# Layer norms of two attention stages moved from VectorE to ScalarE, and a zero fill moved to another queue

**Profile.** How to read it: one execution, slowest core, us unless ns; L and a number is a source line. 1 busy time by engine, 2 the same in 40 slices (tenths; PEclk the granted TensorE clock), 3 DMA queues, 4 the chain that set the end, 5 groups by cost and what they waited for, 6 DMA issues and landing times.

```text
span 3024.0 us, 38557 instructions
## 1 busy us (share of the span) xinstructions
PE 2684.7 (89%) x14740; PEld 1687.1 (56%) x14740; DVE 1456.6 (48%) x3277; ACT 1086.4 (36%) x1599; POOL 973.4 (32%) x620
## 2 busy tenths in 40 slices
PE   6677899999999999982899999947899999899997
PEld 3333455555555555542788888825444444367886
DVE  3454555555565556541212222126676767535555
ACT  2343344434444444430112212113276767541111
POOL 5656355555555555564000000032112212110001
PEclk8797999999999999995899999969799999979999
DMA  2200100000000000002445444210000000000000
GB/s 102 79 12 32 34 11 31 11 11 16 25 14 13 11 17 11 6 1 103 187 150 184 155 165 177 105 45 15 23 16 16 27 16 13 9 12 27 21 22 30
DMA packets 58872, 147.87 MB, mean 49 GB/s; under 512 B 18889, under 2 KB 37473, under 8 KB 51905
## 3 DMA queue, kind: packets, MB, share of 16 engines
q1 hardware_dynamic: 52000, 122.72, 11.7%
q0 software_dynamic: 4528, 14.95, 1.4%
q10 hardware_dynamic: 2160, 7.74, 0.7%
HBM read 126.50 MB, written 18.74 MB: 48 GB/s over the span
## 4 chain that ended last, share of the span: by engine, by line
PE 39%; ACT 5%; DVE 4%; issue 3%; POOL 1%; DMA 0%; POOLq 0%; ACTq 0%; DVEq 0%
PE PS L1379 11%; PE PS L1923 6%; PE PS L1390 5%; PE PS L1911 4%; ACT y_P L1097 3%; PE PS L1025 3%; PE PS L1008 2%; PE PS L1042 2%; DVE y_Mx L1148 1%; PE PS L1054 1%; PE PS L1072 1%; PE PS L1710 1%; PE PS L1065 1%; DVE st L110 1%; POOL l_ga L1854 1%
## 5 line engine op out<-in xcount | busy, mean ns | idle before, releaser
L855 POOL TENSOR_TENSOR x_A<-x_A,x_P 128x1024 f32<-128x1024 f32 x192 | 453.9, 2364 | 222.3 <-ACT x_P L742 208.4
L787 DVE CUSTOM_DVE_ANT_0 x_junk<-PS,x_mb 128x512 bf16<-128x512 f32 x512 | 331.0, 685 | 334.3 <-PE PS L667 333.7
L1148 DVE TENSOR_REDUCE y_Mx<-PS 128x1 f32<-128x512 f32 x512 | 326.1, 684 | 125.0 <-PE PS L1042 123.4
L742 ACT ACTIVATE x_P<-PS,x_kb 128x1024 f32<-128x1024 f32 x256 | 271.7, 1112 | 227.3 <-PE PS L639 225.4
L1379 PE MATMUL PS<-m_xt,m_w 128*128 128x256 f32 x1472 | 324.9, 381 | 20.5 <-issue 18.8
L1379 PEld LDWEIGHTS PS<-m_xt,m_w 128*128 128x128 f32 x1472 | 278.6, 191 | 63.1 <-issue 24.6
L1097 ACT ACTIVATE y_P<-PS 128x1024 f32<-128x1024 f32 x256 | 248.5, 1024 | 128.7 <-PE PS L1025 127.3
L652 PE MATMUL PS<-x_P,x_V 128*64 128x512 f32 x1024 | 246.1, 602 | 0.0
L635 PE MATMUL PS<-x_Q,x_K 64*128 64x512 f32 x1536 | 230.2, 404 | 0.0
L1546 DVE SCALAR_TENSOR_TENSOR m_h<-PS,m_fb,m_g 128x256 f32<-128x256 f32 x184 | 88.9, 484 | 264.8 <-ACT m_g L1458 264.8
L1923 PE MATMUL PS<-n_xp,n_wp 128*128 128x512 f32 x816 | 211.0, 408 | 4.3 <-POOL n_wp L2039 4.3
(11 more groups left out here) (287 smaller groups left out, 3962.8 us busy)
## 6 DMA issues: line engine op xcount, KB each, us to landing
m_w<-in_m_w SPq DMA_DIRECT2D x23, 2048.0 KB, 8.0
m_v<-in_m_w SPq DMA_DIRECT2D x23, 1024.0 KB, 10.0
x_w<-in_x_w SPq DMA_DIRECT2D x32, 384.0 KB, 3.0
xs<-zt POOLq DMA_DIRECT2D x16, 368.0 KB, 6.6
m_xb<-xs SPq DMA_DIRECT2D x23, 256.0 KB, 2.9
ys<-m_yb SPq DMA_DIRECT2D x23, 256.0 KB, 2.2
n_wg<-in_n_w SPq DMA_DIRECT2D x17, 256.0 KB, 2.8
x_cT<-in_ctxT SPq DMA_DIRECT2D x4, 1024.0 KB, 5.2
```

The costliest lines, as they stand in the source:

```text
L742: act.e.activation(Pt[gt % 6][:], PS[:, 2 * i:2 * i + 2, :], ACT.Exp, bias=kb[u // 8 % 2][:, kt:kt + 1], scale=scale).then_inc(s["exp"], 1)
L787: dve.e.tensor_tensor_reduce(junk[j % 2][:], ring.bank("max", v, j), mb[b % 2][:, half * 512:half * 512 + 512], 1.0, -3e38, ALU.add, ALU.m ...
L855: pool.e.tensor_tensor(A[u % 2][:], Pt[(gt - 1) % 6][:] if kt == 1 else A[u % 2][:], Pt[gt % 6][:], ALU.add).then_inc(s["add"], 1)
L1148: dve.e.tensor_reduce(Mx[v % 2][:, h, qt, half:half + 1], ring.bank("max", v, j), AX.X, ALU.max).then_inc(s["red"], 1)
```

**Starting point.**

- time, median of 3 runs: 3024.7 us (3022.34 to 3026.4)
- the profiled execution, and its span: 3025.77 us, 3024.0 us
- busy in the span: TensorE 2684.7 us (89%), VectorE 1456.6 (48%), ScalarE 1086.4 (36%), GpSimd 973.4 (32%)
- 0 to 75 us: TensorE busy 45.90 us, VectorE 29.00, ScalarE 21.59, GpSimd 39.01; granted clock 0.84
- 75 to 150 us: TensorE busy 47.67 us, VectorE 32.84, ScalarE 26.31, GpSimd 45.71; granted clock 0.80
- 150 to 300 us: TensorE busy 115.66 us, VectorE 77.65, ScalarE 60.97, GpSimd 92.78; granted clock 0.85
- 300 to 1280 us, four stretches: TensorE busy 96.9 to 99.4% of each; granted clock 0.98 to 1.00
- GpSimd issues the 16 zero fills: at 73.10 us, 8.85 us; a median of 6.6 us to landing

**Task.**

```python
def _layernorm(x, axis=-1, eps=1e-05):
    m = jnp.mean(x, axis=axis, keepdims=True)
    v = jnp.var(x, axis=axis, keepdims=True)
    return (x - m) / jnp.sqrt(v + eps)

# x: (4, 512, 256) float32
x = _layernorm(x + _L0_attn_ref(x, ...))    # 8 heads; norms x first: (x - mu) * rsqrt(var + eps) * gamma + beta
x = _layernorm(x + _L0_xattn_ref(x, ctx_1024, ...))    # 16 heads, 1024 keys
x = _layernorm(x + _L0_ffn_ref(x, ...))
x = _layernorm(x + _L1_attn_ref(x, ...))
x = _layernorm(x + _L1_xattn_ref(ctx_1024, ctx_1024, x, ...))
x = _layernorm(x + _L1_ffn_ref(x, ...))
```

**Patch.** ScalarE does the norms j = 0 to 11 (`act_norm`), as one Identity with scale rstd and bias shift; GpSimd works out shift = -mean * rstd. The statistics of norm j wait for the rstd of norm j - 1, since ScalarE's norm no longer reads `mv`. In `once` the steps of the input norms 2 and 3 come in three slots (statistics, norm, transposes) where they came in two. The residual add in cross-attention waits for the norm before it. The zero fills are issued by the SP queue after the loads of `x`, and their memset comes before the windows. The norms of the later stages stay as they were.

```diff
@@ -97,15 +97,17 @@
         st6 = sbuf(ctx, "st6", [P, 4, 6])
         mv = sbuf(ctx, "mv", [P, 4, 2])
         rstd = sbuf(ctx, "rstd", [P, 4])
+        shift = sbuf(ctx, "shift", [P, 4])
         ex = sbuf(ctx, "ex", [P, 2, NT])
         g = sems("g", "ident ex half x0 x1 x2 x3 past clean xz")
-        ln = sems("ln", "st ag eps rstd nrm tp xt")
+        ln = sems("ln", "st ag eps neg pow rstd nrm tp xt")
 
         def wide(v, n):
             return v.unsqueeze(2).broadcast_to([P, v.shape[1], n])
 
 
         def dve_stats(dve, j, b):
+            dve.wait_ge(ln["rstd"], j)
             for i in range(4):
                 dve.e.bn_stats(st6[:, i, :], x[:, 4 * b + i, :]).then_inc(ln["st"], 1)
             for i in range(4):
@@ -116,9 +118,25 @@
             pool.wait_ge(ln["ag"], 4 * j + 4)
             pool.wait_ge(ln["nrm"], 4 * j)
             pool.e.tensor_scalar(rstd[:], mv[:, :, 1], LN_EPS, None, ALU.add).then_inc(ln["eps"], 1)
+            if j < 12:
+                pool.e.tensor_scalar(shift[:], mv[:, :, 0], -1.0, None, ALU.mult).then_inc(ln["neg"], 1)
             pool.wait_ge(ln["eps"], j + 1)
             pool.wait_ge(g["ex"], 1)
-            pool.e.tensor_tensor(rstd[:], rstd[:], ex[:, 0, 0:4], ALU.pow).then_inc(ln["rstd"], 1)
+            if j < 12:
+                pool.e.tensor_tensor(rstd[:], rstd[:], ex[:, 0, 0:4], ALU.pow).then_inc(ln["pow"], 1)
+                pool.wait_ge(ln["neg"], j + 1)
+                pool.wait_ge(ln["pow"], j + 1)
+                pool.e.tensor_tensor(shift[:], shift[:], rstd[:], ALU.mult).then_inc(ln["rstd"], 1)
+            else:
+                pool.e.tensor_tensor(rstd[:], rstd[:], ex[:, 0, 0:4], ALU.pow).then_inc(ln["rstd"], 1)
+
+        def act_norm(act, j, b, dst=None):
+
+            act.wait_ge(ln["rstd"], j + 1)
+            for i in range(4):
+                t = 4 * b + i
+                act.e.activation(x[:, t, :] if dst is None else dst(t), x[:, t, :], ACT.Identity, bias=shift[:, i:i + 1],
+                                 scale=rstd[:, i:i + 1]).then_inc(ln["nrm"], 1)
 
         def dve_norm(dve, j, b, dst=None):
             dve.wait_ge(ln["ag"], 4 * j + 4)
@@ -209,9 +227,9 @@
                 3: [("tp", -3, 1), ("turn", 1, 0), ("max", 2, 0), ("pv", 0, 3), ("max", 2, 1), ("rec", -1, 0), ("ot", -2, 2),
                     ("ot", -2, 3)],
             }
-            once = {(0, 0): [("v", 0, 0), ("tp0", 1, 0), ("tp0", 1, 1)], (0, 1): [("v", 1, 0)], (0, 3): [("zeros", 0, 0), ("prefetch", 0, 0)],
-                    (1, 1): [("st0", 2, 0), ("nr0", 2, 0)], (1, 2): [("tp0", 2, 0), ("tp0", 2, 1)],
-                    (2, 2): [("st0", 3, 0), ("nr0", 3, 0)], (2, 3): [("tp0", 3, 0), ("tp0", 3, 1)]}
+            once = {(0, 0): [("v", 0, 0), ("tp0", 1, 0), ("tp0", 1, 1)], (0, 1): [("v", 1, 0)], (0, 3): [("prefetch", 0, 0)],
+                    (1, 1): [("st0", 2, 0)], (1, 2): [("nr0", 2, 0)], (1, 3): [("tp0", 2, 0), ("tp0", 2, 1)],
+                    (2, 2): [("st0", 3, 0)], (2, 3): [("nr0", 3, 0)], (3, 0): [("tp0", 3, 0), ("tp0", 3, 1)]}
             first = ([("st0", 0, 0), ("nr0", 0, 0), ("tp0", 0, 0), ("tp0", 0, 1), ("k", 0, 0), ("q", 0, 0), ("sums", 0, 0)]
                      + [("max", 0, j) for j in range(4)] + [("k", 1, 0)] + [("max", 0, j) for j in range(4, 8)]
                      + [("turn", 0, 0), ("q", 1, 0), ("max", 1, 0), ("max", 1, 1), ("st0", 1, 0), ("nr0", 1, 0)])
@@ -391,6 +409,12 @@
                             act.e.activation(E[v % 2][1][:], ring.bank("den", v, j), ACT.Copy).then_inc(s["dev"], 1)
                         elif name == "tp":
                             act_turn(act, 4 + b, b, j, ring.bank("tp", 4 + b, j))
+                        elif name == "nr":
+                            act_norm(act, 4 + b, b)
+                        elif name == "nr0":
+                            act.wait_ge(g[f"x{v}"], 16)
+                            act.wait_ge(ln["tp"], 2 * (v - 1))
+                            act_norm(act, v, v, lambda t: xh[:, t % 8, :])
                         elif name == "tp0":
                             act.wait_ge(s["qk"], 48)
                             act_turn(act, v, v, j, ring.bank("tp", v, j), cols)
@@ -423,14 +447,9 @@
                         elif name == "st":
                             dve.wait_ge(s["res"], 16 * (b + 1))
                             dve_stats(dve, 4 + b, b)
-                        elif name == "nr":
-                            dve_norm(dve, 4 + b, b)
                         elif name == "st0":
                             dve.wait_ge(g[f"x{v}"], 16)
                             dve_stats(dve, v, v)
-                        elif name == "nr0":
-                            dve.wait_ge(ln["tp"], 2 * (v - 1))
-                            dve_norm(dve, v, v, lambda t: xh[:, t % 8, :])
 
             def pool_prog(pool):
                 pool.e.memset(ex[:, 0, :], -0.5).then_inc(g["ex"], 1)
@@ -439,6 +458,7 @@
                     pool.e.memset(Mq[i][:], 0.0).then_inc(s["pad"], 1)
                 pool.e.memset(oner[:].bitcast(F32), 1.0).then_inc(s["one"], 1)
                 pool.e.memset(onef[:], 1.0).then_inc(s["one"], 1)
+                pool.e.memset(zt[:], 0.0).then_inc(s["zt"], 1)
                 for u, t in windows():
                     gt = u * T + t - 1
                     if 0 < gt < n * T and gt % T > 0:
@@ -474,13 +494,6 @@
                                 pool.wait_ge(s["sum"], 2 * (i - 1))
                                 pool.e.tensor_tensor(wvs[:], wvi[:, :, :, 0] if i == 1 else wvs[:], wvi[:, :, :, i], ALU.add).then_inc(s["sum"], 1)
                                 pool.e.tensor_tensor(bvs[:], bvi[:, :, 0] if i == 1 else bvs[:], bvi[:, :, i], ALU.add).then_inc(s["sum"], 1)
-                        elif name == "zeros":
-                            pool.e.memset(zt[:], 0.0).then_inc(s["zt"], 1)
-                            pool.wait_ge(s["zt"], 1)
-                            xsz = xs.rearrange("(p r) d -> p (r d)", p=P)
-                            zn = zt.shape[1]
-                            for q in range(16):
-                                pool.e.dma_start(xsz[:, q * zn:(q + 1) * zn], zt[:]).then_inc(g["xz"], 16)
 
             def sp_prog(sp):
                 for b in range(NB):
@@ -488,6 +501,11 @@
                                    a["x"].rearrange("(t p) d -> p t d", p=P)[:, 4 * b:4 * b + 4, :]).then_inc(g[f"x{b}"], 16)
                     if b == 0:
                         sp.e.dma_start(ident[:], a["ident"]).then_inc(g["ident"], 16)
+                sp.wait_ge(s["zt"], 1)
+                xsz = xs.rearrange("(p r) d -> p (r d)", p=P)
+                zn = zt.shape[1]
+                for q in range(16):
+                    sp.e.dma_start(xsz[:, q * zn:(q + 1) * zn], zt[:]).then_inc(g["xz"], 16)
                 for u, t in windows():
                     for name, v, j in side(u, t):
                         if name == "den" and v < n - 1:
@@ -769,6 +787,10 @@
                             act_turn(act, 8 + v // 8, v // 8, j, ring.bank("tp", 8 + v // 8, j))
                         elif name == "atp":
                             act_turn(act, 7, 3, j, ring.bank("tp", 7, j))
+                        elif name == "nr":
+                            act_norm(act, 8 + v // 8, v // 8)
+                        elif name == "anr":
+                            act_norm(act, 7, 3)
 
             def adds(gt):
 
@@ -807,6 +829,7 @@
                             xv = x[:, 4 * b + 2 * j:4 * b + 2 * j + 2, :]
                             dve.wait_ge(s["ob"], 2 * (v // 2) + j + 1)
                             dve.wait_ge(s["res"], 2 * (v // 2) + j - 1)
+                            dve.wait_ge(ln["nrm"], 4 * (b + 5))
                             dve.e.tensor_tensor(xv, ring.bank("wo", v, j).rearrange("p (t d) -> p t d", t=2), xv, ALU.add).then_inc(s["res"], 1)
                         elif name == "ind":
                             dve.wait_ge(xw[f"c{b % 2}"], 16 * (b // 2 + 1))
@@ -824,8 +847,6 @@
                         elif name == "st":
                             dve.wait_ge(s["res"], 8 * (b + 1))
                             dve_stats(dve, 8 + b, b)
-                        elif name == "nr":
-                            dve_norm(dve, 8 + b, b)
                         elif name == "arec":
                             dve.wait_ge(s["adc"], 16)
                             dve.e.reciprocal(ax["C"][:], ax["C"][:]).then_inc(s["arec"], 1)
@@ -835,8 +856,6 @@
                         elif name == "ast":
                             dve.wait_ge(s["ares"], 16)
                             dve_stats(dve, 7, 3)
-                        elif name == "anr":
-                            dve_norm(dve, 7, 3)
 
             def pool_prog(pool):
                 begin(pool)
```

**Effect.** The edit saved 1.2% of the run time.

| | before | after |
|---|---|---|
| time, medians of 4 runs each | 3023.52 us (3019.97 to 3026.4) | 2985.21 us (2984.15 to 2990.56) |
| ratio after / before | | 0.9877, 95% interval 0.9860 to 0.9894 |
| span of the profiled execution | 3024.0 us | 2984.0 us |

A forecast was written before the change was run, and what follows sets the result against it. Bound by TensorE waiting for VectorE in self-attention and a nearly full TensorE in cross-attention. Gains of 7.5, 5, 5, 5 and 5 (27.5 us), less 3, 2 and 1, net about 21, cut to 18: 3007 us, between 2994 and 3019.

The forecast's parts named there:

- VectorE's norms hold up TensorE in self-attention: Self-attention: norms sit in the chain where TensorE waits for VectorE; taking them off gives 7.5, 5 and 5 us.
- 5 us of clock: Self-attention: 5 us gained for the TensorE clock that the shorter stalls no longer cost.
- Four matmuls of 3.78 us: Self-attention, first norm: after TensorE stood 8.88 us, four 512-column matmuls took 3.78 us instead of 1.98, read as half speed.
- cross-attention, where TensorE is nearly full: First cross-attention: only TensorE's 7.7 us of waits for the merged row maxima can go; 5 us counted.
- the forecast of 18: Whole kernel: 18 us gained, from a net of about 21 us with some lost to other waits.
- the start would lose about 3 us: Start: ScalarE must finish batch 1's norm before the first exponential, which started at 44.85 us; about 3 us later.
- the two more GpSimd operations of each norm: Start and end of cross-attention: the shift adds two small GpSimd operations to each norm, about 2 us lost together.
- the zeros on the queues: First loads: the zeros share the DMA queues with these loads, which have slack; 1 us lost.
- 3 of the 21 us: Same slots: of net about 21 us gained, some is lost to other waits, leaving 18.
- GpSimd gets rid of the zeros: Self-attention: the zeros leave GpSimd; no gain of its own was given.
- The other side: Zeros ahead of the weights and ScalarE waiting for rstd cost more than the norms give: 3034 us; slower 0.05.

**Why the time fell further than forecast.**

The main cause: VectorE's norms were stretched while GpSimd worked beside them, mostly on its adds, from 0.41 us a tile to as much as 2.56. A stretched set of four delayed the row maxima that TensorE waits for, and mostly left TensorE at half speed for some microseconds. The change moved these norms to ScalarE, where four tiles take 2.06 us beside the same adds. What shows it is the norm left on VectorE, in its old places and with the zeros where they were, but in a form with a sum for each partition (and without the scaling by rstd): no tile took over 0.54 us. At the end of cross-attention this kernel was 40.1 us ahead of the one before, the change 40.7; the whole took 2990.81 us against 3021.66, ratio 0.9911 (0.9885 to 0.9936; the change 0.9877). With the scaling put back as a second pass in the same form, cross-attention took 972.3 us, against 987.5 before and 971.0 with the change; that kernel as a whole was slower than before (3042.85 us), since it loses 26.6 us behind this stage, where it does two passes for each norm too. That those later norms are the whole of this loss is not shown.

The Trainium skill has the cause on the page "SBUF — State Buffer", section "Who interferes with whom": a `tensor_scalar` in a mode that uses both of VectorE's ports shares a pair with GpSimd, whichever comes first holds it for its whole instruction, and the form that writes out its accumulator is not concerned. The traces agree in the times: one add is 2.36 us, the worst tile of a norm 2.56, and the accumulator form stays at 0.54. Which mode a norm ran in, no row shows.

Point by point:

- **That VectorE's norms hold up TensorE in self-attention**, by about 7.5, 5 and 5 us at three norms and 5 us of clock, 22.5 in all: right, and a little small. The same exponential behind each of these norms, followed in both traces, comes earlier by another 9.9, 8.8 and 6.3 us, and all of self-attention, behind the late start, gives 28.4 us. One sign was misread. Four matmuls of 3.78 us were given as the half speed behind TensorE's wait of 8.88 us; they come over 16 us behind it, and in between TensorE had its full clock (0.99 from 102 to 112 us). Right behind the wait the score matmuls took 1.65 us where they take 0.97 at full speed.
- **That cross-attention, where TensorE is nearly full, could give only TensorE's waits for the row maxima, 7.7 us, of which 5 were counted**: this is the step that failed. The mechanism was there, its size was not: the stage gave 16.5 us, and the 11.5 us more are over half of the 22 by which the traces' 40.0 us beat the forecast of 18. Each of three norms cost 2.6 us of waiting, which the list of waits shows, and then up to about 3 us at the clock's lower level, which it doesn't: before the change six score matmuls took 1.65 us behind such a norm and 0.97 at the same place after it, and the granted clock in the 30 us around each norm was 0.89, 0.89 and 0.94, after it 1.00. A fourth norm, early in the stage, gave 1.5 us. The forecast counted the clock in self-attention and forgot it here. With this stage's norms alone back on VectorE the kernel took 2999.75 us, 14.5 more than the change, and the stage 12.7 more. The difference to 16.5 lies within what executions with these norms on VectorE differ by: the stage took 983.6, 985.9 and 987.5 us in three such traces, with equal waits but more or less time at the lower clock behind them, and 970.9 to 971.0 in three without.
- **That the start would lose about 3 us, since ScalarE does batch 1's norm ahead of the first exponential, the two more GpSimd operations of each norm 2 and the zeros on the queues 1**: the first exponential came 4.2 us later. With that norm moved behind it, it came 3.7 us earlier again, but of this only 0.2 was left some 40 us further on: TensorE's clock fell there instead. The 2 us are not seen where they were expected, at the end of cross-attention: the lead is 40.7 us there, 41.2 at the first norm behind the expert stage and 40.0 at the end. The zeros on the queues cost nothing that was seen: with them back on GpSimd the first exponential came at 49.21 us, against 49.05.
- **That 3 of the 21 us would be lost to other waits in the same slots**: about so. Between the last input norm and the first norm behind self-attention the lead falls from 20.6 to 17.9 us, and the 28.4 us have this loss in them. To which waits it goes is not shown.
- **That GpSimd gets rid of the zeros** was counted for nothing by itself. Alone, that move gives 9.1 us (ratio 0.9969, 0.9956 to 0.9983), because rstd then comes before the adds and the input norm of batch 2 takes 1.39 us instead of 5.85. With the norms on ScalarE and the zeros back on GpSimd the kernel takes 2988.76 us (0.9898, 0.9872 to 0.9925), as the whole change within the intervals. The two parts remove the same stall, so their gains don't add.
- **The other side, 3034 us from zeros ahead of the weights and ScalarE waiting for rstd**, did not come: ScalarE waits for GpSimd's part of the norm only at the first two norms and at the last of its twelve; for the others the statistics come early enough.

**What to carry to other kernels.**

When one engine's instruction takes several durations for one shape, look at what its neighbour does at that moment before pricing its move: here a set of four norms took 1.4 us undisturbed, and 5 to 10 beside a run of GpSimd's adds. Price a stall on TensorE as its wait and the half-speed stretch that may follow it, also in a stage where TensorE looks 98% busy. And follow one repeated event through both traces: steps show which instruction pays, and two parts of a change that remove the same step must not be added.

**What the runs showed of the hardware.**

- VectorE's plain `tensor_scalar` on 128x256 float32 in SBUF takes 0.41 us undisturbed and up to 2.56 us beside GpSimd's `tensor_tensor`; with an accumulator output its median is 0.48 us (one scalar operand) or 0.54 us (two), and it never took over 0.54, with GpSimd adding or not. GpSimd's add stays at a median of 2.36 us with both forms.
- A wait of 2.6 us on TensorE, at the full granted clock until then, was followed by a stretch at the lower level in eight of nine cases (three such waits in each of three traces): over the 30 us around it the granted clock was 0.89 or 0.94, in the ninth 1.00. So such a wait cost up to about 3 us more in clock, and not the same in each execution.
